# Attention strips in pairs, whose feed-forward phases take six and eight token rows

## What was changed

Two neighbouring strips (14 token rows) now share two phases of everything from the output projection on. The phase of the even strip takes its first 6 rows (3 full tiles); that of the odd strip takes the even strip's seventh row and its own seven (8 rows, 4 full tiles). Attention still goes by strips. `oT` is as wide as two strips, and an odd phase reads it from column `PHASE` = 336 on. The loop's body holds two turns, one even and one odd; the order inside a turn is as before. Everywhere behind attention `TILES` becomes `tiles(odd)` and `T` becomes `tiles(odd) * TP`, on VectorE, ScalarE and GpSimd too; the DMAs of residual and store take the rows of a phase, in two pieces (even) or four (odd).

```diff
+LOOP = 2
+PHASE = TP * (TILES - 1)
+assert (STRIPS - DEPTH - LOOP) % 2 == 0
+
+
+def tiles(odd):
+
+    return TILES - 1 + odd % 2
 
 
...
-        oT = sb("oT", [128, CHUNKS, TOKENS])
+        oT = sb("oT", [128, CHUNKS, 2 * T + SLOT - SIDE])
...
-            for d in range(-DEPTH, 1):
-                turn(d)
-            with eng.Fori(1, STRIPS - DEPTH) as d:
-                turn(d)
+            for d in range(-DEPTH, LOOP):
+                turn(d, d % 2)
+            with eng.Fori(LOOP, STRIPS - DEPTH, 2) as d:
+                turn(d, LOOP)
+                turn(d + 1, LOOP + 1)
             for d in range(STRIPS - DEPTH, STRIPS):
-                turn(d)
+                turn(d, d % 2)
 
...
+            def phase_pieces(tile, dram, i, odd):
+
+                low, high = strip_rows(i)
+                even_rows, odd_rows = tile[0:SIDE, :, :], tile[SLOT:SLOT + SIDE, :, :]
+                if odd % 2 == 0:
+                    a = cut(dram, low, 6)
+                    return (even_rows[:, 0:3, :], a[:, 0:5:2, :]), (odd_rows[:, 0:3, :], a[:, 1:6:2, :])
+                a, b = cut(dram, low - 1, 5), cut(dram, high, 3)
+                return ((even_rows[:, 0:3, :], a[:, 0:5:2, :]), (odd_rows[:, 0:2, :], a[:, 1:4:2, :]),
+                        (even_rows[:, 3, :], b[:, 1, :]), (odd_rows[:, 2:4, :], b[:, 0:3:2, :]))
...
-            def halves(t):
-
-                return [(slice(SLOT * n, SLOT * n + SLOT), slice(t * TP + SIDE * n, t * TP + SIDE * n + SLOT))
+            def halves(t, start=0):
+
+                at = start + t * TP
+                return [(slice(SLOT * n, SLOT * n + SLOT), slice(at + SIDE * n, at + SIDE * n + SLOT))
                         for n in range(2)]
...
-            def second_norm(s):
+            def second_norm(s, odd):
                 pe.wait_ge(that_done, s + 1)
-                transpose_tiles(take(s, "T2"), that, flat).then_inc(T2_filled, 1)
+                ps = take(s, "T2")
+                for t in range(tiles(odd)):
+                    ins = nc.tensor.transpose(ps[0:C, t * TP:t * TP + LANES], that[:, t, :], flat[:, :])
+                ins.then_inc(T2_filled, 1)
 
...
-            def out_project(i):
+            def out_project(i, odd):
                 pe.wait_ge(oT_done, (i + 1) * PAIRS)
                 ps = take(i, "out")
-                for t in range(TILES):
+                for t in range(tiles(odd)):
                     for c in range(CHUNKS):
-                        for lanes, tokens in halves(t):
+                        for lanes, tokens in halves(t, PHASE * (odd % 2)):
                             ins = nc.tensor.matmul(ps[lanes, t * C:(t + 1) * C], oT[:, c, tokens],
                                                    wo[:, c, :], start=(c == 0), stop=(c == CHUNKS - 1))
                 ins.then_inc(out_filled, 1)
 
-            def gate_scores(s):
+            def gate_scores(s, odd):
                 ps = take(s, "gate")
                 pe.wait_ge(tT_done, s + 1)
-                for t in range(TILES):
+                for t in range(tiles(odd)):
                     for a, b in ((0, 0), (0, 1), (1, 0)):
                         for lanes, tokens in halves(t):
                             ins = nc.tensor.matmul(ps[lanes, t * E:(t + 1) * E], tT[a][:, tokens], gw_hl[b][:, :],
                                                    start=a + b == 0, stop=a == 1)
                 ins.then_inc(gate_filled, 1)
 
-            def ffn_up(s, n, parts=1):
+            def ffn_up(s, odd, n, parts=1):
                 ps = take(s, f"up{n}")
                 if n == 0:
                     pe.wait_ge(tT_done, s + 1)
-                product(ps[:, 0:T], lambda h: w1_hl[h][:, n * 128:(n + 1) * 128],
-                        lambda h: tT[h][:, 0:T], parts).then_inc(up_filled, 1)
-
-            def ffn_down(s, e):
+                product(ps[:, 0:tiles(odd) * TP], lambda h: w1_hl[h][:, n * 128:(n + 1) * 128],
+                        lambda h: tT[h][:, 0:tiles(odd) * TP], parts).then_inc(up_filled, 1)
+
+            def ffn_down(s, odd, e):
                 ps = take(s, f"down{e}")
                 pe.wait_ge(gelu_done, s * UP + (e + 1) * EC)
-                for t in range(TILES):
+                for t in range(tiles(odd)):
                     for j in range(EC):
                         for lanes, tokens in halves(t):
                             ins = nc.tensor.matmul(ps[lanes, t * C:(t + 1) * C], hT[:, e * EC + j, tokens],
...
-            def down_copy(s, e):
+            def down_copy(s, odd, e):
 
                 n = s * E + e
                 if not first(s):
                     act.wait_ge(acc_done, n - E + 1)
                 act.wait_ge(down_done, n + 1)
-                copy(yb[e][:, :, :], mm[bank(f"down{e}")][0:LANES, 0:TILES * C].rearrange(
+                copy(yb[e][:, 0:tiles(odd), :], mm[bank(f"down{e}")][0:LANES, 0:tiles(odd) * C].rearrange(
                     "p (t c) -> p t c", c=C)).then_inc(yb_done, 1)
 
...
-            def gelu(s, n):
+            def gelu(s, odd, n):
                 if n % EC == 0 and not first(s):
                     act.wait_ge(down_done, (s - 1) * E + n // EC + 1)
                 act.wait_ge(up_filled, s * UP + n + 1)
-                nc.scalar.activation(hT[:, n, 0:T], mm[bank(f"up{n}")][:, 0:T], ACT.Gelu,
+                nc.scalar.activation(hT[:, n, 0:tiles(odd) * TP], mm[bank(f"up{n}")][:, 0:tiles(odd) * TP], ACT.Gelu,
                                      scale=drop[:, 1:2]).then_inc(gelu_done, 1)
 
...
-            def outputs_copy(i, p):
-
-                if p == 0 and not first(i):
-                    dve.wait_ge(out_filled, i)
+            def outputs_copy(i, odd, p):
+
+                if p == 0 and not (isinstance(i, int) and i < 2):
+                    dve.wait_ge(out_filled, i - odd % 2)
                 dve.wait_ge(heads_done, i * PAIRS + p + 1)
                 src = mm[bank(f"att{p}")][:, 0:CHUNKS * 2 * N].rearrange("p (c r e) -> p c r e", c=CHUNKS, r=WS)
-                dst = oT[:, :, 0:T].rearrange("p c (r e) -> p c r e", e=SIDE)
+                dst = oT[:, :, T * (odd % 2):T * (odd % 2) + T].rearrange("p c (r e) -> p c r e", e=SIDE)
                 lo = SHIFT + 2 * WS * p
                 fit = min(2 * WS, SIDE - lo)
                 ins = nc.vector.tensor_copy(dst[:, :, :, lo:lo + fit], src[:, :, :, 0:fit])
...
-            def residual(i):
+            def residual(i, odd):
                 if not first(i):
                     dve.wait_ge(acc_done, (i - 1) * E + 1)
                 dve.wait_ge(xb_done, i + 1)
                 dve.wait_ge(out_filled, i + 1)
-                nc.vector.tensor_tensor(x1[:, :, :], mm[bank("out")][0:LANES, 0:TILES * C].rearrange(
-                    "p (t c) -> p t c", c=C), xb[:, :, :], ALU.add).then_inc(x1_done, 1)
-
...
+            def add_bias(s, odd, e):
                 pool.wait_ge(yb_done, s * E + e + 1)
-                nc.gpsimd.tensor_tensor(yb[e][:, :, :], yb[e][:, :, :],
-                                        b2s[:, e:e + 1, :].broadcast_to([LANES, TILES, C]),
+                nc.gpsimd.tensor_tensor(yb[e][:, 0:tiles(odd), :], yb[e][:, 0:tiles(odd), :],
+                                        b2s[:, e:e + 1, :].broadcast_to([LANES, tiles(odd), C]),
...
```

More of the change, by code:

```diff
@@ L248, in turns, with phase_tiles, moved, moved_before @@
         def turns(eng, turn):
-            for d in range(-DEPTH, 1):
-                turn(d)
-            with eng.Fori(1, STRIPS - DEPTH) as d:
-                turn(d)
+            for d in range(-DEPTH, LOOP):
[3 more added lines that the diff above has]
+                turn(d + 1, LOOP + 1)
             for d in range(STRIPS - DEPTH, STRIPS):
-                turn(d)
+                turn(d, d % 2)
         def first(s):
             return isinstance(s, int) and s == 0
+        def phase_tiles(s, odd):
+            if isinstance(s, int):
+                return s // 2 * 7 + 3 + 4 * (odd % 2)
+            return (s >> 1) * 7 + 3 + 4 * (odd % 2)
+        def moved(s, odd):
+            return (s * 3 + 2 + odd % 2) * 16
+        def moved_before(s, odd):
+            return (s * 3 - odd % 2) * 16
         @block.sync
         def _(sp):
-            def rows(dram, i):
+            def strip_rows(i):
                 low = i * WS + SHIFT
@@ L271, in rows, with cut, strip_pieces @@
                         skip_runtime_bounds_check_because="it is a row of image i >> 3")
[L272 to L279, removed]
+                return low, high
+            def cut(dram, first_row, count):
+                return dram[bass.ds(first_row, count), :, :].rearrange("r c e -> c r e")
+            def strip_pieces(tile, dram, i, odd):
+                low, high = strip_rows(i)
+                even_rows, odd_rows = tile[0:SIDE, :, :], tile[SLOT:SLOT + SIDE, :, :]
+                if odd % 2 == 0:
+                    a = cut(dram, low, WS)
+                    return (even_rows[:, 0:4, :], a[:, 0:7:2, :]), (odd_rows[:, 0:3, :], a[:, 1:6:2, :])
```

(163 more changed lines are left out.)

149 lines of the change are left out of this document (71 added, 78 removed).

## What the kernel has to compute

```python
x = x + attention(ln(x, 1e-6))            # roll by 3, windows 7x7, softmax with bias and masks, w_out, roll back
t = tokens(x)
n = ln(t, 1e-5)
probs = softmax(n @ gate_w + gate_b)      # 4 experts
masked = probs * top2_mask(probs); masked /= masked.sum(-1) + 1e-9
h = gelu(n @ w1[e] + b1[e])               # 96 -> 384, for each expert e
y = h @ w2[e] + b2[e]                     # 384 -> 96
out = t + sum_e masked[e] * y[e]
```

## Baseline

| | before |
|---|---|
| median of 3 runs, us | 4165.8 |
| profiled execution: its own time, us | 4165.57 |
| profiled execution: span, us | 4163.7 |
| TensorE matmul (PE) busy, us (share) | 4093.7 (98%) |
| VectorE (DVE) busy | 3406.9 (82%) |
| ScalarE (ACT) busy | 3297.8 (79%) |
| GpSimd (POOL) busy | 2123.4 (51%) |
| mean granted TensorE clock (1 is full, 2.4 GHz) | 0.993 |
| DMA, share of 16 engines' span on the main queue | 31.0% |
| bytes that instruction loads took (two queues), MB | 0.80 |
| longest single wait of PE on another engine, us | 19.6, before the first matmul |

### Its profile

How to read it: one execution, slowest core, us unless ns; L and a number is a source line. 1 busy time by engine, 2 the same in 40 slices (tenths; PEclk the granted TensorE clock), 3 DMA queues, 4 the chain that set the end, 5 groups by cost and what they waited for, 6 DMA issues and landing times. The chain is left out here.

```text
span 4163.7 us, 216337 instructions
## 1 busy us (share of the span) xinstructions
PE 4093.7 (98%) x85892; PEld 3300.2 (79%) x85892; DVE 3406.9 (82%) x8870; ACT 3297.8 (79%) x6268; POOL 2123.4 (51%) x2446
## 2 busy tenths in 40 slices
PE   5999999999999999999999999999999999999998
PEld 3788888888888888888888888888888888888876
DVE  6888888888888888888888888888888888888884
ACT  3787888788788878888887888788788878888885
POOL 1455455555555555554555455455555555554554
PEclk8999999999999999999999999999999999999999
DMA  2233223322332332233233223322322332233231
GB/s 65 59 61 74 59 58 69 68 58 60 74 61 58 65 72 58 59 72 64 58 62 74 59 58 69 67 58 60 74 60 58 65 71 58 59 72 63 58 64 38
DMA packets 315779, 262.63 MB, mean 63 GB/s; under 512 B 183531, under 2 KB 315499, under 8 KB 315724
## 3 DMA queue, kind: packets, MB, share of 16 engines
q1 hardware_dynamic: 312824, 260.22, 31.0%
q10 hardware_dynamic: 2900, 1.61, 0.2%
HBM read 41.12 MB, written 19.27 MB: 15 GB/s over the span
## 5 line engine op out<-in xcount | busy, mean ns | idle before, releaser
L686 ACT ACTIVATE hT<-mm,drop 128x392 f32<-128x392 f32 x1536 | 853.6, 587 | 431.6 <-PE mm L367 409.4
L486 PE MATMUL mm<-w2s,hT 128*64 128x96 f32 x24576 | 1084.2, 246 | 0.9 <-ACT hT L686 0.9
L486 PEld LDWEIGHTS mm<-w2s,hT 128*64 128x64 f32 x24576 | 1050.0, 137 | 20.5 <-ACT hT L686 1.6
L1033 POOL TENSOR_TENSOR yb<-yb,b2s 128x384 f32<-128x384 f32 x512 | 547.6, 1070 | 500.6 <-ACT yb L607 500.6
L795 DVE SCALAR_TENSOR_TENSOR prob<-ps_s,score_scale,bias 128x588 f32<-128x588 f32 x512 | 421.8, 824 | 247.8 <-PE ps_s L424 220.6
L1007 POOL TENSOR_TENSOR ve<-mv,eps 128x4 f32<-128x4 f32 x256 | 51.6, 202 | 1102.6 <-DVE mv L773 1102.6
L1041 POOL TENSOR_TENSOR yb<-yb,gate 128x384 f32<-128x384 f32 x512 | 421.7, 834 | 356.8 <-DVE gate L905 356.8
L367 PE MATMUL mm<-tT_high,w_high 97*128 97x392 f16 (+1 forms) x1792 | 517.5, 337 | 5.7 <-ACT hT L686 2.8
L367 PE MATMUL mm<-tT_high,w_low 97*128 97x392 f16 (+1 forms) x1792 | 506.6, 329 | 0.0
L367 PE MATMUL mm<-tT_low,w_high 97*128 97x392 f16 (+1 forms) x1792 | 506.3, 329 | 0.0
L816 DVE TENSOR_TENSOR prob<-prob,rowinv 128x588 f32<-128x588 f32 x512 | 483.9, 945 | 17.7
(11 more groups left out here) (125 smaller groups left out, 7969.2 us busy)
## 6 DMA issues: line engine op xcount, KB each, us to landing
vd<-v SPq DMA_DIRECT2D x512, 384.0 KB, 5.6
x_in<-in_x SPq DMA_DIRECT2D x384, 42.0 KB
xr<-in_x SPq DMA_DIRECT2D x384, 42.0 KB
out<-acc SPq DMA_DIRECT2D x384, 42.0 KB
x_in<-in_x SPq DMA_DIRECT2D x128, 21.0 KB
xr<-in_x SPq DMA_DIRECT2D x128, 21.0 KB
out<-acc SPq DMA_DIRECT2D x128, 21.0 KB
w1s<-in_w ACTq DMA_DIRECT2D x1, 576.0 KB
```

Of the source, the lines that this page charges most:

```text
L486: ins = nc.tensor.matmul(ps[lanes, t * C:(t + 1) * C], hT[:, e * EC + j, tokens], w2s[:, e * EC + j, :], start=(j == 0), stop=(j == EC - 1))
L686: nc.scalar.activation(hT[:, n, 0:T], mm[bank(f"up{n}")][:, 0:T], ACT.Gelu, scale=drop[:, 1:2]).then_inc(gelu_done, 1)
L1033: nc.gpsimd.tensor_tensor(yb[e][:, :, :], yb[e][:, :, :], b2s[:, e:e + 1, :].broadcast_to([LANES, TILES, C]), ALU.add).then_inc(biased_don ...
```

## Measured

Change in run time: +4.2%.

The changed kernel takes 4337.5 us (median of 4 runs, 4335.27 to 4345.9), the kernel before 4166.02 us (median of 4). The ratio is 1.0417, with a 95% interval of 1.0399 to 1.0435: slower by 4.2%. The prediction was 4010 us.

A forecast was written before the change was run, and what follows sets the result against it. The prediction took TensorE to bound the loop: 4165.8 us less 165 us of matmul time gives 4001 us, and 13 us of new waits, less a little hidden elsewhere, made it 4010 us, between 3990 and 4050.

The forecast's parts named there:

- TensorE bounds the loop: Whole loop: the matmul engine is busy in all 32.30 us of a turn, VectorE in 26.98, so less matmul time shortens it.
- turn of 32.3 us: Loop of the kernel before: length taken for one turn, with TensorE busy in all 32.30 us.
- the 31.0 that it gave: Loop of the changed kernel: a turn falls to about 31.0 us, of which VectorE's 26.98 us fill 87%.
- Half a tile fewer per strip: Down products, output projection and gate: 3.5 tiles instead of 4 save 1.29 us a strip, 165 us over 128 strips.
- New waits of 0.1 us a turn: VectorE fuller, GELUs and copies reaching the PSUM ring later: allowance of 0.1 us a turn, 13 us in all.
- The strongest way to end slower: TensorE waits for instructions: 3 us at each of 60 backward jumps, 180 us, about 4190 us; any slower end had 0.05.
- the plain sum: Whole kernel: 4165.8 us less the 165 us of saved matmul time, 4001 us, before any new waits.

The follow-up runs named there:

- the body of 1822 records: Changed kernel, loop of two turns on all engines, with part of TensorE's key, query, up, output and down products left out for a shorter body: 4151.33 us, one run.

## Afterwards

### Why the prediction was wrong

The main cause is the loop of two turns in TensorE's program. Its code for two turns is loaded anew in each pass (759 packets of instructions in the run instead of 43), and each of the 59 jumps back makes the matmul engine wait, 168.5 us in all. The granted clock then drops from 2.4 to 1.2 GHz for some 6 us behind many of these waits: behind 46 of 59 it fell within the first seven matmuls. With the kernel before and a loop of two turns alone, four tiles in every strip as ever, the time went from 4166 to 4768 us. With TensorE's turns written out in the changed kernel, so that it has no jump, the time fell from 4337.5 to 4199 us: 138 of the 171 us by which the changed kernel is slower than the one before. The other 33 us, and the saving of 165 us that did not come, are idle time and matmul time that stay without a jump; a second wait, told below, goes with them, and its causes are shown only in part.

- **TensorE bounds the loop.** Right. It was busy for 98% of the span and stood idle for next to nothing inside the loop. The prediction's turn of 32.3 us was a window of that length which it had chosen itself, though, so "32.30 of 32.30" shows the saturation but not the length of a turn. The store's DMAs start at the same place in each turn, and those of the kernel before are 31.75 us apart, so that a turn without the 1.29 us is about 30.5 us and not the 31.0 that it gave:

```profile
1545.89 2.13 SPq L289 DMA_DIRECT2D out<-acc  x4
...
1577.64 2.13 SPq L289 DMA_DIRECT2D out<-acc  x4
```

- **Half a tile fewer per strip, 1.29 us, 165 us in all.** Right in mechanism and for the products themselves: two experts' down products took 2.97 us with three tiles against 3.96 with four. Over a whole pair of turns at the full clock TensorE was busy for 61.28 us instead of 63.50, 2.22 us less instead of 2.58, so the sum was a seventh too large. Against the 165 us that were to go off, 338 us came on.
- **New waits of 0.1 us a turn, 13 us in all.** This step failed, and by far the most: 338 us came on, 5.6 us for each pair of turns. They are 168.5 us of waits at the jumps, 32 us of other idle time, and 137 us of matmul time, most of it at half clock. The wait for instructions had been left out of the sum. The prediction looked for new waits among the engines (GELUs and copies that reach the PSUM banks late); that wait stayed small: PE waited on ScalarE's GELUs, in front of the up products, for 2.8 us both before and after.
- **The strongest way to end slower: 3 us at each of 60 jumps, about 4190 us, given 5% together with all else.** The mechanism was the right one, and 2.86 us of idle time a jump is almost its number. It missed two things: its chance was far too low, and behind the idle time comes a time at half clock, for which the price had no term. 137 us of matmul time came back, of which an estimate from the mean clocks (0.966 over 4336.6 us against 0.993 over 4163.7) puts 118 us down to the clock. The mark was in the page before: 43 packets of instructions for 121 passes through about 1342 matmul and load records each. These can't have been loaded again in each pass, so the body stayed on the chip, and doubling it put that at stake.

The Trainium skill (page "Runtime: NRT & Kernel Launch", section "Instruction fetch mechanics") says that fetching runs ahead in sequence only, in blocks of 16 KiB, and that a taken branch to something outside the window of two pages stalls until the target has come. The trace agrees: 59 waits of 2.86 us stand at the seam of two passes, and writing TensorE's turns out, with no jump, takes all of them away though 10.67 MB are still loaded. On TensorE more than two blocks of 256 are held, though: the one turn of the kernel before, 1342 records, is longer, and its jumps cost no wait. The same section gives TensorE's buffer as 2048 instructions, 256 to a block of 16 KiB. By the runs a body of 1342 matmul and load records is kept, and one of 1822 is not. Waits and register operations come on top of these counts, but they are few: by the page's 256 to a block, the 651 packets of the kernel without a jump hold at most 166656 instructions, against its 163208 records, 2% more. So the body of 1822 records has an estimated 1860 instructions, under 2048, and was loaded again all the same; the measurement decides. In each pass 8.8 packets came for it, where 1860 instructions fill 7.3 blocks. So reading ahead past the jump may be what pushes the body's head out; no run here shows that.

The loops are not the whole of it. With TensorE's turns written out, the changed kernel takes 4199 us, still 0.75% more than the kernel before instead of 4% less. There, once in two turns, TensorE waits for the DMAs that spread the values (126.1 us in 65 waits). Three things meet, all in the traces. First, the product of the weighted values (`attend`) of a turn comes sooner after the last one of the turn before, which frees the buffer: 1544.96 + 0.17 - 1533.44 = 11.69 us of PE's work (counted to where it would start, 0.17 us behind the start of the matmul in front of it) instead of 1559.13 - 1546.71 = 12.42 us. Second, the DMAs are issued later after that last product, by 1535.98 - 1533.44 = 2.54 us instead of 1548.68 - 1546.71 = 1.97. The store of the result stands ahead of them on the same queue; in an odd phase, with four pieces as before the change, it starts 0.07 us ahead of that last product instead of 0.82 us. The kernel before, and below it the changed kernel with TensorE written out:

```profile
1545.89 2.13 SPq L289 DMA_DIRECT2D out<-acc  x4
1548.68 4.64 SPq L284 DMA_DIRECT2D vd<-v  x4
...
1533.37 2.14 SPq L333 DMA_DIRECT2D out<-acc  x4
1535.98 4.73 SPq L328 DMA_DIRECT2D vd<-v  x4
```

Third, each takes longer to land, as the pages' lines show (in order: the kernel before, the changed kernel with TensorE written out):

```profile
vd<-v SPq DMA_DIRECT2D x512, 384.0 KB, 5.6
```

```profile
vd<-v SPq DMA_DIRECT2D x512, 384.0 KB, 6.8
```

With the loop of two turns alone, on full strips, it is 7.0 us, so this third part appears without the phases; it goes with the constant loading of instructions, which takes its 1.1 to 1.3% of the same 16 DMA engines. That it is caused by it is argued, not shown. Two runs that would settle it were not made: the kernel before with TensorE written out (loading without phases), and the changed kernel with two buffers for the spread values, so that they are copied a turn earlier. Open, too, is how much of the time above the plain sum (4001 us, the time before less the 165 us) this wait makes up in the kernel without a jump. It is 198 us by the median, and 217 us in the profiled execution, the slowest of its four: idle time makes 4216.1 - 4014.1 - 70.0 = 132 us, and busy time above 4093.7 - 165 another 85 us, at a mean clock of 0.977.

The jump's wait and the wait on the values replace each other. With a jump every fourth turn (4291 us), 29 jumps cost 2.87 us each and 31 pairs without a jump waited 1.94 us each for the values. So the jumps' own net price in the changed kernel is 4337.5 - 4199 = 138 us, and the changed kernel would have missed the forecast 4010 us without them too.

### What to carry to other kernels

Before a loop body is made longer, set its count of instructions beside what is known to stay: a body that leaves the instruction queue nearly silent (43 packets for 121 passes here) is kept, and one that is loaded again in each pass can cost more than the work that the longer body saves (here 602 us for a doubling alone). Shortening the engine that bounds a loop also shortens the time for the transfers that are fitted between two of its pieces; look for the transfer whose distance to its reader is closest to its own duration. A removed wait gives back only what it cost beyond the wait that takes its place (here 138 of 338 us).

### What the runs showed of the hardware

- A jump back over code that is not kept cost TensorE 2.86 us of idle time on average in the changed kernel, and 5.9 us, in two waits, in the kernel that has two full turns in its loop.
- Behind such a wait of 2.85 us the granted clock went to 0.50 for about 6 us, though PE was busy for all of that time, and a 392-column matmul took 0.33 us instead of 0.17 us. The clock fell within the first seven matmuls behind 46 of 59 such waits.
- Written out without a jump, TensorE's code, some 10 packets of 16 KB for two turns, was streamed without a wait at the seams; what was loaded (10.67 MB) was nearly as much as with the loop (12.44 MB). Some 1.8 packets more come with each jump.
- TensorE's body of 1822 matmul and load records was loaded anew in each pass (8.8 packets each time), that of 1342 was not (43 packets in the whole run).
